# A graph layer on one core: tables from 32-row tiles, split transfers, b1 in the ReLU, six groups gathered ahead

### What is the reference?

```python
h = relu(layernorm(x))
msg = concat([h[dst], h[src] - h[dst]])        # per edge, 64 wide
m = relu(relu(relu(msg @ W1 + b1) @ W2 + b2) @ W3 + b3) @ W4 + b4
out = x + segment_sum(m, dst) / max(count(dst), 1)
```

### What does the change do?

- Both tables are made from matmuls over 32 rows (the four 32-row blocks of the transposed x, each at its own `tile_position`) with 64 columns, into four banks, where before one matmul over 128 rows with a block-diagonal weight of 256 columns made four nodes' rows. The block-diagonal weights and their copies go.
- Banks are copied out a chunk at a time (24 nodes per partition), where it was eight nodes.
- B is staged in the (still unused) gather buffers and a tail, where it was a ring of three buffers.
- Loads of x and stores of A and B over 125 rows become one over 112 and one over 13.
- The copies of transposed source indices go from ScalarE to VectorE, and the write order within them changes.
- b1 leaves table A and becomes the bias of the first ReLU of the loop; the split of the biases moves to the end of the preparation.
- The traffic of the base table goes from SyncE's queue to GpSimd's.
- `GP`, the groups gathered in the preparation, goes from 15 to 6.

```diff
-    PB = [0, 1, 3, 6, 9, 11, PN]
-    CB = [min(b * PW, NC) for b in PB]
+    CB = [0, 8, 24, 48, 72, 88, NC]
...
-    GP = U - 1
+    GP = 6
...
-        bank = [ctx.enter_context(nc.psum_tensor(f"bank{i}", [P, 512], fp32)) for i in range(8)]
+        banks = ctx.enter_context(nc.psum_tensor("bank", [P, 8, 512], fp32))
+        bank = [banks[:, i, :] for i in range(8)]
...
-            B_sb = psb("B_sb", [NP, BS, CM, H1])
-            RS = 5
-            A_r = psb("A_r", [NP, RS, PW, H1])
+            B_head = B_g[:].rearrange("p u j d -> p (u j) d")
+            KH = max(k for k in range(KC + 1) if CB[k] <= U * T)
+            B_tail = psb("B_tail", [NP, NC - CB[KH], H1])
+            RS = 2
+            A_r = psb("A_r", [NP, RS, CM, H1])
...
+            PM = NP // 16 * 16
+            halves = (slice(0, PM), slice(PM, NP))
...
+            def fours(b0, k):
+
+                return banks[0:NP, b0:b0 + NQ, 0:len(quads(k)) * H1].rearrange("p c (q d) -> p c q d", d=H1)
...
+                pool.wait_ge(base_ready, 1)
+                nc.gpsimd.dma_start(base_tab.rearrange("(q r) -> q r", r=GR), base_i[:]).then_inc(base_out, 16)
+                pool.wait_ge(base_out, 16)
+                nc.gpsimd.dma_start(base_bc[:], base_tab.partition_broadcast(P)).then_inc(baseb_in, 16)
+                nc.gpsimd.dma_start(base_row[:], base_tab.rearrange("(o g) -> o g", o=1)).then_inc(base_in, 16)
-                for b in range(BS):
-                    pool.wait_ge(B_out[b], 16 * len(range(b, KC, BS)))
+                pool.wait_ge(B_out, 32 * KC)
                 for g in range(GP):
                     gather(pool, g, g)
...
-                    sp.wait_ge(tabB_cp, PB[k + 1])
-                    sp.dma_start(Bv[:, CB[k]:CB[k + 1], :], B_sb[:, k % BS, 0:CB[k + 1] - CB[k], :]).then_inc(B_out[k % BS], 16)
+                    sp.wait_ge(tabB_cp, k + 1)
+                    for r in halves:
+                        sp.dma_start(Bv[r, CB[k]:CB[k + 1], :], B_rows(k)[r, :, :]).then_inc(B_out, 16)
...
+                def table_B(k):
+                    q, n = quads(k), len(quads(k))
+                    act.wait_ge(hT_tr, k + 1)
+                    for i in range(0, n, NQ):
+                        m = min(NQ, n - i)
+                        nc.scalar.activation(hT[:, q[0] + i:q[0] + i + m, :].rearrange("p q n -> p (q n)"),
+                                             bank[k % 2 * 2 + i // NQ][:, 0:m * NP], ACT.Copy).then_inc(hT_cp, 1)
+                    act.wait_ge(tabB_mm, k + 1)
+                    nc.scalar.activation(by_c(B_rows(k)), fours(4, k), ACT.Copy).then_inc(tabB_cp, 1)
...
+                def table(k, w, b0):
+
+                    for i, q in enumerate(quads(k)):
+                        for c in range(NQ):
+                            d = slice(c * D, (c + 1) * D)
+                            last = nc.tensor.matmul(bank[b0 + c][0:NP, i * H1:(i + 1) * H1], hT[d, q, :], w[d, :],
+                                                    start=True, stop=True, tile_position=(c * D, 0))
+                    return last
...
+                for k in range(KC):
+                    pe.wait_ge(h_ready, k + 1)
+                    if k >= 2:
+                        pe.wait_ge(hT_cp, sum(copies[:k - 1]))
+                    for i, q in enumerate(quads(k)):
+                        last = nc.tensor.transpose(hT_bank(k, i), cen[:, q * NQ * D:(q + 1) * NQ * D], ident[0:NP, 0:NP])
+                    last.then_inc(hT_tr, 1)
+                    pe.wait_ge(hT_cp, sum(copies[:k + 1]))
+                    if k >= 1:
+                        pe.wait_ge(tabB_cp, k)
+                    table(k, w1b, 4).then_inc(tabB_mm, 1)
...
+                for k in range(KC):
+                    if k == 0:
+                        pe.wait_ge(tabB_cp, KC)
+                    elif k == 1:
+                        pe.wait_ge(src_cp, GR)
+                        pe.wait_ge(dst_cp, GR)
+                    else:
+                        pe.wait_ge(A_rest, k - 1)
+                    table(k, w1d, A_banks(k)).then_inc(tabA_mm, 1)
+                    if k == 0:
+                        pe.wait_ge(dst_fp, 1)
+                        for r in range(GR):
+                            if r >= 2:
+                                pe.wait_ge(dst_cp, r - 1)
+                            index_rows(r, dst_raw, 2)
...
+                for r in range(GR):
+                    dve.wait_ge(idx_tr, r + 1)
+                    nc.vector.tensor_copy(src_T[:, :, :].rearrange("p (q r) j -> p r q j", r=GR)[:, r, :, :],
+                                          idx_ps(0, r).rearrange("p (j q) -> p q j", j=T)).then_inc(src_cp, 1)
...
-                            nc.scalar.activation(h1[:, b, :], z1[b][0:H1, :], ACT.Relu).then_inc(h1_ready, 1)
+                            nc.scalar.activation(h1[:, b, :], z1[b][0:H1, :], ACT.Relu, bias=b1c[:]).then_inc(h1_ready, 1)
```

More of the change, by code:

```diff
@@ L37, in build @@
     NQ = 4
-    PW = 2 * NQ
-    PN = -(-NC // PW)
-    PB = [0, 1, 3, 6, 9, 11, PN]
-    KC = len(PB) - 1
-    CB = [min(b * PW, NC) for b in PB]
+    CB = [0, 8, 24, 48, 72, 88, NC]
+    KC = len(CB) - 1
     CM = max(CB[k + 1] - CB[k] for k in range(KC))
@@ L100, in build @@
         b2c = sb("b2c", [H2, 1])
-        b_row = sb("b_row", [1, 2, H3])
-        b_r = sb("b_r", [1, 2, H3])
-        b_p = sb("b_p", [1, 3, 2, H3], bf16)
+        b1c = sb("b1c", [H1, 1])
+        b_row = sb("b_row", [1, H3])
+        b_r = sb("b_r", [1, H3])
+        b_p = sb("b_p", [1, 3, H3], bf16)
         A_p = sb("A_p", [NP, NC, 3, H1], bf16)
-        b_k = sb("b_k", [3, 2, H3], bf16)
+        b_k = sb("b_k", [3, H3], bf16)
         ones_b = sb("ones_b", [3, P], bf16)
@@ L120, in build @@
         ssq_ready, sd_ready, h_ready = sem("ssq_ready"), sem("sd_ready"), sem("h_ready")
-        bdB_ready, bdA_ready = sem("bdB_ready"), sem("bdA_ready")
+        w1d_ready = sem("w1d_ready")
         src_fp, dst_fp, idx_tr, src_cp, dst_cp = sem("src_fp"), sem("dst_fp"), sem("idx_tr"), sem("src_cp"), sem("dst_cp")
         hT_tr, hT_cp, tabB_mm, tabB_cp, tabA_mm = sem("hT_tr"), sem("hT_cp"), sem("tabB_mm"), sem("tabB_cp"), sem("tabA_mm")
-        BS = 3
-        B_out = [sem(f"B_out{i}") for i in range(BS)]
+        B_out = sem("B_out")
         A_hi, A_rest, A_mid, A_lo, A_out = sem("A_hi"), sem("A_rest"), sem("A_mid"), sem("A_lo"), sem("A_out")
@@ L173, in build @@
             RH = RL // 2
-            R0 = PN
             ZC = 2500
+            PM = NP // 16 * 16
+            halves = (slice(0, PM), slice(PM, NP))
             def cols(t, k):
@@ L187, in spread, with quads, B_rows, by_c @@
                 return t[:, CB[k]:CB[k + 1]].unsqueeze(2).to_broadcast([NP, CB[k + 1] - CB[k], D])
[L189 to L197, removed]
+            def quads(k):
+                return range(CB[k] // NQ, CB[k + 1] // NQ)
+            def B_rows(k):
+                return B_head[0:NP, CB[k]:CB[k + 1], :] if k < KH else B_tail[:, CB[k] - CB[KH]:CB[k + 1] - CB[KH], :]
+            def by_c(t):
+                return t.rearrange("p (q c) d -> p c q d", c=NQ)
+            def hT_bank(k, i):
+                return bank[k % 2 * 2 + i // NQ][:, i % NQ * NP:(i % NQ + 1) * NP]
+            def fours(b0, k):
+                return banks[0:NP, b0:b0 + NQ, 0:len(quads(k)) * H1].rearrange("p c (q d) -> p c q d", d=H1)
+            def A_banks(k):
+                return 4 - k % 2 * 4
+            def idx_ps(b0, r):
+                return bank[b0 + r % 2][:, 0:T * QP]
             block = prep.enter_context(nc.Block(no_gpsimd_drain=True))
-            hT_ps, B_ps = bank[2:4], bank[6:8]
-            A_ps = bank[4:6] + bank[2:4]
             @block.gpsimd
@@ L231, in _ @@
             def _(sp):
+                xv = x.rearrange("(p c) d -> p (c d)", p=NP)
                 def load_x(k):
-                    sp.dma_start(cols(x_sb, k).rearrange("p c d -> p (c d)"),
-                                 x.rearrange("(p c) d -> p (c d)", p=NP)[:, CB[k] * D:CB[k + 1] * D]).then_inc(x_in[k], 16)
+                    for r in halves:
+                        sp.dma_start(x_sb[r, CB[k] * D:CB[k + 1] * D], xv[r, CB[k] * D:CB[k + 1] * D]).then_inc(x_in[k], 16)
                 def load_ids(raw, arr, s):
@@ L257, in _ @@
                 sp.dma_start(b2c[:], b2.rearrange("(d o) -> d o", o=1)).then_inc(w2_in, 16)
+                sp.dma_start(b1c[:], b1.rearrange("(d o) -> d o", o=1)).then_inc(w2_in, 16)
                 Bv = B_tab.rearrange("(p c) d -> p c d", p=NP)
                 for k in range(KC):
-                    sp.wait_ge(tabB_cp, PB[k + 1])
-                    sp.dma_start(Bv[:, CB[k]:CB[k + 1], :], B_sb[:, k % BS, 0:CB[k + 1] - CB[k], :]).then_inc(B_out[k % BS], 16)
[L263 to L272, removed]
+                    sp.wait_ge(tabB_cp, k + 1)
+                    for r in halves:
+                        sp.dma_start(Bv[r, CB[k]:CB[k + 1], :], B_rows(k)[r, :, :]).then_inc(B_out, 16)
                 sp.wait_ge(zero_set, 1)
```

(178 more changed lines are left out.)

15 lines of the change are left out of this document (4 added, 11 removed).

### Where does the old version spend its time?

How to read it: one execution, slowest core, us unless ns; L and a number is a source line. 1 busy time by engine, 2 the same in 40 slices (tenths; PEclk the granted TensorE clock), 3 DMA queues, 4 the chain that set the end, 5 groups by cost and what they waited for, 6 DMA issues and landing times. The chain is left out here.

```text
span 4147.2 us, 91152 instructions
## 1 busy us (share of the span) xinstructions
PE 4034.7 (97%) x27708; PEld 2768.7 (67%) x27708; DVE 1174.1 (28%) x2541; ACT 1632.2 (39%) x4099; POOL 3079.1 (74%) x3251
## 2 busy tenths in 40 slices
PE   6899999999999999999999999999999999999998
PEld 4577777776666666666666666666666666666666
DVE  4222222222222222222222222222222222222222
ACT  3344444444333333333333333333333333333334
POOL 4777777777777777777777777777777777777774
PEclk7899999999999999999999999999999999999998
DMA  4211111111111111111111111111111111111111
GB/s 139 49 29 29 29 29 29 29 29 29 29 29 29 29 29 29 29 29 29 29 29 29 29 29 29 29 28 29 29 28 29 29 29 28 29 29 29 29 29 31
DMA packets 199388, 132.90 MB, mean 32 GB/s; under 512 B 143066, under 2 KB 145455, under 8 KB 198902
## 3 DMA queue, kind: packets, MB, share of 16 engines
q0 software_dynamic: 103136, 105.82, 13.5%
q1 hardware_dynamic: 96122, 26.65, 2.9%
q10 hardware_dynamic: 96, 0.02, 0.0%
HBM read 120.97 MB, written 9.60 MB: 31 GB/s over the span
## 5 line engine op out<-in xcount | busy, mean ns | idle before, releaser
L148 POOL DMA_INDIRECT B_g<-B_tab,idx x3223 | 3058.5, 949 | 1014.5 <-issue 978.4
L703 DVE CAST OT<-bank 96x512 bf16<-96x512 f32 x806 | 553.6, 687 | 2617.0 <-PE bank L648 2617.0
L640 PE MATMUL bank<-ident,B_g 128*64 128x128 f32 x6448 | 890.6, 282 | 39.3 <-DMA B_g<-B_tab,idx 16.8
L631 PE MATMUL bank<-h,w 64*128 64x512 f32 x1612 | 906.5, 642 | 0.0
L617 PE MATMUL bank<-w,h 128*128 128x64 f32 x6448 | 891.8, 281 | 0.0
L640 PEld LDWEIGHTS bank<-ident,B_g 128*64 128x64 f32 x6448 | 733.0, 140 | 202.9 <-DMA B_g<-B_tab,idx 175.9
L617 PEld LDWEIGHTS bank<-w,h 128*128 128x128 f32 x6448 | 781.1, 191 | 99.3 <-issue 6.3
L672 ACT ACTIVATE h<-bank,b2c 128x512 f32<-128x512 f32 x806 | 554.2, 688 | 695.3 <-PE bank L631 695.3
L662 ACT ACTIVATE h<-bank 128x256 f32<-128x256 f32 x806 | 309.6, 384 | 1082.6 <-PE bank L617 1080.9
L677 ACT ACTIVATE h<-bank 64x512 f32<-64x512 f32 x806 | 476.6, 591 | 619.2 <-PE bank L640 618.7
L648 PE MATMUL bank<-ident,O 128*96 128x128 f32 x3224 | 533.0, 289 | 24.5 <-DVE O L698 24.5
(11 more groups left out here) (75 smaller groups left out, 686.5 us busy)
## 6 DMA issues: line engine op xcount, KB each, us to landing
B_g<-B_tab,idx POOLq DMA_INDIRECT x3223
A_w<-A_tab SPq DMA_DIRECT2D x806, 12.0 KB
A_tab<-A_p SPq DMA_DIRECT2D x2, 1125.0 KB
big<-zeros SPq DMA_DIRECT2D x5, 322.3 KB
out_dram<-o_sb SPq DMA_DIRECT2D x10, 156.2 KB
big<-in_src SPq DMA_DIRECT2D x1, 1536.0 KB
big<-in_dst SPq DMA_DIRECT2D x1, 1536.0 KB
B_tab<-B_sb SPq DMA_DIRECT2D x2, 750.0 KB
```

Of the source, the lines that this page charges most:

```text
L148: nc.gpsimd.indirect_dma_start(out=B_g[:, u, j, :], out_offset=None, in_=B_tab[:, :], in_offset=bass.IndirectOffsetOnAxis(ap=idx[:, u, j:j ...
L631: nc.tensor.matmul(z2[b][:, :], w2[:], h1[:, b, :], start=True, stop=True).then_inc(behind_dstready, 1)
L640: last = nc.tensor.matmul(z1[b][0:H1, j * P:(j + 1) * P], B_g[:, u, j, :], ident[:], start=False, stop=(j == T - 1))
L703: nc.vector.tensor_copy(OT[:, b, :], ot_ps[0:KA, :]).then_inc(otc_ready, 1)
```

### How fast was the old version?

| | |
|---|---|
| median of 3 runs | 4151.08 us (4148.73 to 4151.92) |
| profiled execution: time, span | 4148.98 us, 4147.2 us |
| PE, POOL busy | 4034.7 us (97%), 3079.1 us (74%) |
| first gather starts | 59.37 us |
| flag written | 98.44 us |
| first matmul of the loop | 122.90 us |
| last gather starts | 4099.27 us |
| granted clock 0 to 50, 50 to 120, 140 to 1000 us | 0.92, 0.50, 1.00 |

### What did the forecast say?

GpSimd's 3,223 gathers, about 1.25 us apart, were taken to set the end; minus 11 us for an earlier first gather plus 4 us of pause was put at minus 7 to minus 9 us, predicted 4142 us, range 4128 to 4166.

### Faster or slower?

About level: a run takes 0.21% less time than it did.

The change took 4144.05 us against 4151.92 us for the kernel before (medians of 17 runs each): a ratio of 0.9979, 95% interval 0.9973 to 0.9986, or 6 to 11 us less. That is a gain clear of the noise, but of only about 0.2%: the interval holds the line of 0.998 that the prediction drew between "faster" and "within 0.2%". In the profiled execution the span fell from 4147.2 to 4141.9 us. The predicted time was 4142 us.

The account below looks back on a forecast made before the run.

Parts of the forecast that it names:

- the loop's start doesn't matter: Before the loop: the 23 us that the flag then waited for GpSimd are worth nothing, since gathers ran through them.
- The first gather near 48 us: In the preparation: B's tables near 39 us, then eight index copies of about 0.9 us; first gather 11 us earlier.
- the ring of three B buffers: In the preparation: ScalarE lost 5.2 us waiting for these buffers of B; the change drops them.
- The pause: Before the loop: GpSimd's 24 gathers run dry near 78 us, loop near 82, so 4 us idle.
- the flag near 81 us: End of the preparation: out near 81 us, where it came at 98.4 before; loop near 82.
- 33 us of VectorE's work after the first gather: In the preparation: 15 us of remainders, 7 of rel_T, 4 of the far test, with bubbles about 33 us.
- The sum: Whole kernel: minus 11 us for the first gather plus 4 us of pause, about minus 7 to minus 9 us.
- The other side: TensorE's tables: no overlap, half clock, each some 30 us longer; flag past 110, time near 4175 us; chance of slower 0.26.

### Why was the prediction right?

**The main cause.** GpSimd's 3,223 gathers follow each other at 1.25 us and set the end; the change starts the first one at 46.7 us in place of 59.4, because its transfers over 125 rows (loads of x, stores of table B) go as 112 and 13 and are done sooner. With that split alone in the kernel before, the first gather started at 47.4 us and the ratio was 0.9960; with the split taken out of the change it went back to 59.3 us, waiting for B's stores, and the kernel was slower than before (1.0027). The two places were not tried apart, but the traces show both. With the split alone the last copy of B ended at 39.4 us in place of 46.4, of which 4.7 us were there at the first copy, before any store of B. From the last copy to the first gather it then took 8.0 us in place of 13.0; the gather came 1.0 us behind the indices, as in the change it came 0.9 us behind them.

The DMA engines were busier meanwhile. The rows below are the first 45 us before, in the change, and in the change with whole transfers, and then a stretch before with B's whole stores in flight; the last two numbers of a row are the share in which the 16 DMA engines were busy and the GB/s that they moved:

```profile
0.00:45.00 45.00, 20.87 (x83) 15.26 (x83) 24.14 (x53) 16.18 (x38) 12.05 (x18) 0.92 0.52 149
0.00:45.00 45.00, 24.95 (x261) 20.72 (x265) 24.42 (x48) 15.78 (x28) 14.58 (x21) 1.00 0.74 193
0.00:45.00 45.00, 21.47 (x241) 18.02 (x241) 22.07 (x43) 15.78 (x28) 13.99 (x21) 1.00 0.53 154
36.00:40.00 4.00, 3.16 (x9) 2.50 (x10) 2.47 (x4) 2.60 (x7) 0.00 (x0) 0.50 0.33 135
```

The Trainium skill, DMA: Bandwidth & Descriptors, in the section on why a DMA increments its semaphore by 16, states that a transfer goes to the largest number of engines up to 16 that divides the slowest dimension of both its sides; an estimate by that rule is 5 for 125 rows, 16 for 112 and 13 for 13. The traces agree for the whole stores: before, each stretch of 4 us from 24 to 52 us, when they were most of the traffic, shows a share of 0.29 to 0.34, which is the work of about five engines of 16. No run here counted the engines of one split transfer.

**That the loop's start doesn't matter: right.** The prediction put no price on the 23 us in which the flag, once written, had waited for GpSimd before the loop was entered. With 15 groups put back into the change the loop started 23 us later than in the change, and the ratio was 0.9965 against 0.9979: no worse, and by the medians better.

**The first gather near 48 us: right, 46.7.** B's last copy ended at 39.2 us (39 forecast) and the eight index copies came one each 0.83 us (0.9 forecast). The prediction named the ring of three B buffers, the transfers, the bias split and the index copies together; the runs give the weight to the transfers. The ring's wait of 4.6 us was still there when the split alone brought the first gather to 47.4 us. All the rest, the tables, the copies by chunk and the moved index copies, is worth about a microsecond of first gather (46.1 to 46.7 us in the executions of the change and its variants with the split, against 47.4), and without the split nothing (59.3 against 59.4).

**The pause: right in kind, too small.** GpSimd has only 24 gathers before the loop and then stands idle until the loop is entered. The prediction had the flag near 81 us (33 us of VectorE's work after the first gather; it was 30.6), the loop one microsecond behind it and a pause of 4 us. The flag came at 77.3, but the loop was entered at 86.7 and the pause was 7.5 us. The step that failed is the one from the flag to the loop: it looked only at the flag. All engines must have ended the preparation, and SyncE's queue was still issuing three zeroing transfers and three small loads, until 85.1 us. With these ahead of the stores of A in the queue, the loop followed the flag by 2.6 us, there was no pause, and the ratio was 0.9964. In all five executions with six groups the loop was entered 1.6 to 2.7 us after the last transfer of the preparation had been issued.

**The sum.** Forecast: minus 11 and plus 4, some 7 to 9 us less; in the traces: minus 12.6 and plus 7.5, 5.2 us less; medians: 7.9 us less. Both terms were too small, with opposite signs, so the total came out partly by luck. Minus 11 and plus 4 alone would give 4144 us, where the median fell; for the two more microseconds of the stated 4142 the prediction gave no working. No trace shows the 3 us or so by which the medians differ more than the two profiled executions; the profiled one of the kernel before lay 2.9 us below its median.

**The other side, row tiles that don't overlap at half clock: didn't happen.** The fear was four times the weight loads at 0.34 us each, and tables some 30 us longer (50 loads for a table before, so 150 more: by its own numbers this is 51 us). A chunk of 24 nodes took 48 weight loads in 2.61 us, 54 ns each. The table of 24 nodes took 2.80 us of TensorE. Before, eight nodes took 2.07 us where the granted clock reads 0.50 (1.2 GHz), so 24 took 6.2 us: 2.2 times as long. The records give 1.00 for the change's preparation, but an operation that both kernels have, the index transposes, says that it too ran at the lower level: eight took 1.61 us in the change, and 1.62 us before at a granted 0.50; at 1.00 four took 0.54 us. The Trainium skill, TensorEngine Tiling, section Overview (Theoretical Speedup), gives up to four times where a dimension is at most 32; this case shows 2.2. The flag came at 76.8 us in the change with 15 groups and at 91.2 us with the split alone, so the change's other parts together brought it forward; that did nothing for the time, since in both GpSimd was gathering all the while.

**The part that costs.** Gathering six groups ahead in place of fifteen was a loss: 14 us slower in the kernel before (ratio 1.0033), where its pause was 16.5 us. In the change the pause was 7.5 us, and with fifteen groups the medians were 0.0014 of the ratio better, which is about the noise of the two. By the medians the whole change (0.9979) is thus a smaller gain than its best part, the split alone (0.9960).

### What carries over to other kernels?

Find the engine whose issue never stops and price a change only by when that engine starts and where it must pause; a loop that starts 23 us later was free here because the gathers ran through the wait. Where the DMA engines' share stays low while a large transfer is in flight, as at a third here, look at its row count: cutting 125 rows into 112 and 13 brought the whole gain. Where all engines meet before a branch, read what each queue still has to issue, not only the value that the branch reads.

### What did the runs show of the hardware?

- A busy share of 97% on TensorE stood beside a GpSimd share of 74%, and GpSimd was the limit: the 0.30 us between two gathers count as idle.
- The granted clock in the records and the matmuls' durations can disagree. In the change it reads 1.00 (2.4 GHz) from 88 to 97 us, where eight matmuls on the gathered rows took 1.91 us; from 97 to 105 us, at the same 1.00, eight took 1.04 us. Here the durations of an operation that both kernels have were the safer sign.
- The pace of the gathers differs between executions. In the profiled one of the kernel with nothing queued behind the stores of A the median gather took 947 ns where the other kernels' show 944; this execution took 4144.81 us, the slowest of its five runs (the others 4133.22 to 4138.14), though it has no pause. Three nanoseconds times 3,223 are 9.7 us, more than the change gained.
- The same three small loads took 4.05 us to issue on SyncE's queue and 7.46 us on ScalarE's, beside stores in flight on SyncE's; with whole 125-row transfers they took 6.92 us on SyncE's. The reason was not looked for.
